# Laying out the first feed-forward weights in runs of 2 KB, with no waits between their pieces and DMA transposes, and loading the first y earlier

## What was changed

The weights `fc` lie in DRAM as 16 pieces of 4 blocks, each block 128 partitions by 512 float32, so that a partition's part of a block is one run of 2 KB (before: 8 KB per partition and piece). The waits that kept the pieces and the transposes apart are gone on both queues. `ASKED` asks for a piece every second chunk and goes on to 20, so that four pieces of `pj` are asked for inside the loop. `yload(0)` is moved to the first step of the last iteration, behind waits for the last readers of the buffer below it. TensorE runs 28 of 32 steps of the first two `pjs` ahead of the first two `wom`. In the start, three orders change: the load of chunks 6 and 7 waits for chunk 4, no longer for chunk 5; `bn(6)` comes ahead of `xrcopy(5)`; `xnorm0(8)` comes later on ScalarE.

```diff
-    fc_d = din("fc", [P, 8 * FF], F32)
+    fc_d = din("fc", [16, 4, P, FH], F32)
...
-        ASKED.append(min(ASKED[-1] + (2 if k >= 4 * (NS - 2) else k % 3 == 1), 16))
+        ASKED.append(min(ASKED[-1] + (2 if k >= 4 * (NS - 2) else 1 - k % 2), 20))
...
+                pjs(0, 0, 28)
+                pjs(1, 0, 28)
                 wom(0)
                 wom(1)
-                pjs(0, 0, 28)
-                pjs(1, 0, 28)
                 pjs(0, 28)
...
         for i in range(4):
             phi(1, "q", i)
-        if NX0 > 8:
-            xnorm0(8)
...
                 phi(s, "k", i)
+                if NX0 > 8 and s == 1 and i == 0:
+                    xnorm0(8)
...
         xrcopy(4)
+        bn(6)
         xrcopy(5)
-        bn(6)
...
         def fload(n):
             if n < 16:
-                wload(fc, fc_d, n * 2 * D, (n + 1) * 2 * D, d_fc[n])
+                e.dma_start(out=fc[:, n * 2 * D:(n + 1) * 2 * D].rearrange("p (a b) -> p a b", a=4),
+                            in_=fc_d[n].rearrange("a p b -> p a b")).then_inc(d_fc[n], 16)
...
                 qgm(ca + 1)
-                if ASKED[ca] < ASKED[ca + 1] and 8 < cn <= NCH:
-
-                    e.wait_ge(d_xt[(cn - 1) % 2], 16 * ((cn - 9) // 2 + 1))
                 for n in range(ASKED[ca], ASKED[ca + 1]):
                     fload(n)
...
         def yload(s):
             if s:
                 e.wait_ge(p_wo, 8 * s)
+            else:
+
+                e.wait_ge(v_at, NCH - 4)
+                e.wait_ge(v_k2, NCH - 4)
...
-        e.wait_ge(d_xb[1], 32)
+        e.wait_ge(d_xb[0], 32)
         for c in range(6, 8):
             xload(c)
...
                 if c - 3 < NCH:
-                    if ASKED[c - 12] < ASKED[c - 11]:
-
-                        e.wait_ge(d_fc[ASKED[c - 11] - 1], 16)
                     xturn(c - 3)
...
                 ystore(4 * (s - 1) + i)
+                if s == NS and i == 0:
+                    yload(0)
...
         xrload(1)
-        yload(0)
```

More of the change, by code:

```diff
@@ L131, in build_program @@
     OT = [sb(f"OT{i}", FH, F32, a_t2) for i in range(3)]
-    assert a_t2[0] <= a_t1[0]
+    assert a_t2[0] <= a_t1[0] and NS % 2 == 0
     RL = [sb(f"RL{i}", FH, BF16, a_t1) for i in range(2)]
@@ L1166, in _prep_host @@
         "wv": by_row(inputs["L0_attn_W_V"]), "wg": by_ft(inputs["L0_attn_W_g_w"]),
-        "wo": by_row(inputs["L0_attn_W_O"]), "fc": by_ft(inputs["L0_ffn_W_fc"]),
+        "wo": by_row(inputs["L0_attn_W_O"]), "fc": np.ascontiguousarray(by_ft(inputs["L0_ffn_W_fc"]).reshape(P, 16, 4, FH)
+                                   .transpose(1, 2, 0, 3)),
         "pj": by_row(inputs["L0_ffn_W_proj"]),
```

## The computation

```python
xn = layernorm(x)                            # x: (8, 4096, 1024)
# gated linear attention with decay, 8 heads of 64
q, k, v = phi(xn @ W_Q.T), phi(xn @ W_K.T), xn @ W_V.T    # phi(u) = elu(u) + 1
gamma = sigmoid(decay_log)
S = gamma * S + outer(k_t, v_t)              # scan over the tokens
z = gamma * z + k_t
out_t = (S . q_t) / (z . q_t + 1e-6)
y = out * sigmoid(xn @ W_g_w.T + W_g_b)
s = y @ W_O.T
# feed-forward with a spiking output
h = relu(xn @ W_fc.T) ** 2                   # 4096 features
u = h @ W_proj.T
spk = mean of 5 steps of: mem = 0.9*mem + u - (mem > 1); (mem_new > 1)
x + s * silu(spk)
```

## Where the time went without the edit

| | before |
|---|---|
| Time, median of 3 runs | 1259.48 us (1258.32 to 1262.28) |
| Profiled execution | 1258.03 us, span 1256.5 us on core 4 |
| TensorE busy | 1212.5 us, 96% |
| VectorE / ScalarE / GpSimd busy | 685.3 / 377.8 / 218.1 us |
| Share of the chain that ended last | TensorE 89%, DMA 6% |
| Busy TensorE, 0 to 100 us | 76.98 us |
| Busy TensorE, 100 to 340 us | 235.63 us of 240 |
| Busy TensorE, 340 to 380 us | 34.52 us of 40 |
| Busy TensorE, 380 to 1100 us | 716.45 us of 720 |

### One profiled run, no edit

One profiled execution on the slowest core, in us unless ns is written; L12 is line 12 of the kernel. 1 busy time (PEld: TensorE's weight loads), 2 busy tenths in 40 slices (PEclk: granted clock), 3 DMA queues, 4 the chain that ended last, 5 costly groups with the idle time before them and its releaser, 6 DMA issues.

```text
span 1256.5 us, 18083 instructions; the slowest of 8 cores (1250.0 to 1256.5 us)
## 1 busy us (share of the span) xinstructions
PE 1212.5 (96%) x6569; PEld 582.9 (46%) x6690; DVE 685.3 (55%) x1085; ACT 377.8 (30%) x640; POOL 218.1 (17%) x295
## 2 busy tenths in 40 slices
PE   5889999999989999999999999999999999999997
PEld 3545555555434444444444444444444444444444
DVE  4466666667617544653464355436544654564366
ACT  4666667643311131023103301320131023003200
POOL 3254454434101100110010011001100110010011
PEclk9999999999989999999999999999999999999999
DMA  8776667569972201220221012002201220121011
GB/s 163 200 170 168 161 169 167 121 151 162 177 155 67 68 17 51 68 66 2 68 68 51 34 51 85 18 34 67 68 17 51 68 68 1 68 68 51 1 51 59
DMA packets 66376, 105.12 MB, mean 84 GB/s; under 512 B 29681, under 2 KB 38258, under 8 KB 64242
## 3 DMA queue, kind: packets, MB, share of 16 engines
q1 hardware_dynamic: 59808, 81.94, 21.9%
q0 software_dynamic: 6336, 22.02, 11.0%
q10 hardware_dynamic: 146, 0.00, 0.0%
HBM read 90.31 MB, written 29.36 MB: 95 GB/s over the span
## 4 chain that ended last, share of the span: by engine, by line
PE 89%; DMA 6%; issue 2%; DVE 2%; ACT 1%; POOL 1%; SPq 0%; DVEq 0%; ACTq 0%; POOLq 0%
PE pb L375 35%; PE pb L356 33%; PE pb L273 10%; PE pb L404 4%; PE pb L286 3%; DMA YBF<-yb_s 2%; DMA XB<-x_tok 1%; DMA wv_sb<-wv 1%; DMA XRB<-XN 1%; PE pb L301 1%; DMA yb_s<-YB 1%; PE pb L322 1%; DMA fc_sb<-fc 1%; PE pb L333 1%; PE pb L293 0%
## 5 line engine op out<-in xcount | busy, mean ns | idle before, releaser
L375 PE MATMUL pb<-pj_sb,HF 128*128 128x512 bf16 x1976 | 443.9, 380 | 2.1
L356 PE MATMUL pb<-XRF,fc_sb 128*128 128x512 bf16 x1756 | 385.9, 379 | 1.9
L375 PEld LDWEIGHTS pb<-pj_sb,HF 128*128 128x128 bf16 x2016 | 197.6, 98 | 239.1 <-issue 2.2
L750 DVE TENSOR_TENSOR HF<-RL,pb 128x512 bf16<-128x512 bf16 x256 | 175.8, 687 | 232.5 <-ACT RL L593 232.5
L356 PEld LDWEIGHTS pb<-XRF,fc_sb 128*128 128x128 bf16 x1792 | 175.3, 98 | 211.4
L593 ACT ACTIVATE RL<-pb 128x512 bf16<-128x512 f32 x256 | 153.1, 598 | 322.6 <-PE pb L356 315.3
L1012 POOL TENSOR_TENSOR OT<-OT,XO 128x512 f32<-128x512 f32 x63 | 79.7, 1265 | 810.6 <-DVE OT L780 810.6
L765 DVE SCALAR_TENSOR_TENSOR AC<-pb,AC 128x512 bf16<-128x512 f32 x252 | 173.9, 690 | 7.6
L598 ACT ACTIVATE TG<-AC 128x512 bf16<-128x512 bf16 x63 | 39.6, 629 | 435.4 <-DVE AC L765 435.4
L761 DVE TENSOR_SCALAR AC<-pb 128x512 bf16<-128x512 f32 x63 | 43.5, 691 | 164.4 <-PE pb L375 164.4
L404 PE MATMUL pb<-wo_sb,YBF 128*128 128x512 bf16 x250 | 66.4, 387 | 5.6 <-DMA YBF<-yb_s 5.3
(11 more groups left out here) (95 smaller groups left out, 842.4 us busy)
## 6 DMA issues: line engine op xcount, KB each, us to landing
XB<-x_tok SPq DMA_DIRECT2D x32, 512.0 KB, 5.0
XO<-x_tok SPq DMA_DIRECT2D x64, 256.0 KB, 3.1
out<-OT SPq DMA_DIRECT2D x63, 256.0 KB, 2.2
fc_sb<-fc POOLq DMA_DIRECT2D x16, 512.0 KB, 7.7
pj_sb<-pj POOLq DMA_DIRECT2D x16, 512.0 KB, 24.2
XRF<-xr_s SPq DMA_DIRECT2D x7, 1024.0 KB, 4.7
xr_s<-XRB SPq DMA_DIRECT2D x4, 1024.0 KB, 4.8
xr_s<-XRA SPq DMA_DIRECT2D x4, 1024.0 KB, 5.8
```

The lines of the kernel that those rows point to most:

```text
L356: m = e.matmul(fbank(f), fc[:, (ft * 8 + dk) * P:(ft * 8 + dk + 1) * P], xr[:, dk * SW:(dk + 1) * SW], start=dk == 0, stop=dk == 7)
L375: m = e.matmul(bank[3 + n % 3], HF[:, ft * SW + t * CH:ft * SW + (t + 1) * CH], pj[:, ft * D + d * FH:ft * D + (d + 1) * FH], start=ft == ...
L750: e.tensor_tensor(out=HF[:, ft * SW:(ft + 1) * SW], in0=RL[f % 2][:], in1=fbank(f), op=ALU.mult)._wait_ge(a_rf, f + 1).then_inc(v_h, 1)
```

## Timing with the edit

Run time went down by 0.94%.

The changed kernel takes 1247.23 us (median of 4 runs, 1246.02 to 1249.42); beside it the kernel before took 1258.9 us. The ratio is 0.9906, with a 95% interval of 0.9887 to 0.9924: 11.7 us less, about 0.9%. The forecast was 1249 us, between 1244.5 and 1256. The profiled execution took 1247.47 us, with a span of 1245.9 us on core 4, which is also the core of the rows of before.

What follows compares the result with a forecast made beforehand. TensorE was taken to set the end, busy nearly without a break from the feed-forward-only stage, so gaps ahead count: 1259.5 - 8.3 - 2 = 1249 us, between 1244.5 and 1256.

Steps and rivals of the forecast that it cites:

- The gap: Behind all attention, first projection by the output weights: 5.3 us waiting for y plus 3 us of slowed clock, 8.3 us removed.
- the crowded stretch: After attention, DMA share 1.02 up to 365 us, four weight pieces queued at 331.40; moving them out should let needed pieces land.
- The term for the mutual waits: Near 78 to 94 us, pieces and DMA transposes no longer wait for each other: 2 of 3.3 us counted as won.
- the stall between 78 and 94 us: GpSimd stands 4.66 us for a DMA transpose; TensorE then waits 1.6 us for a buffer and 1.7 us for a transpose.
- the reordered start: Changed order in the starts of chunks 5 to 8, counted as nothing.
- The strongest way to the other side: 2 KB pieces beside transposes delay each of 12 by 1.7 us: 20 us, time 1271 us; chance of slower 0.06.

## Looking back

### Why the prediction was right, and which of its reasons was the main one

The main cause is one gap that closed. Behind the attention TensorE waited 5.3 us for the y of the first super tile, and its granted clock was 0.64 and 0.67 in the two stretches of 5 us there. From the first feed-forward group to the third output projection, with equal work between, the kernel before took 91.5 us (median of the cores), the changed one 85.0. The earlier request for weight pieces, with the waits between pieces and transposes gone, is enough to close it. With y asked for late and used first again, but the new schedule of the pieces kept, the kernel took 1244.6 us (0.990 of before) and that stretch 83.7 us; with the old schedule put back as well, and nothing else, 1256.3 us (1.000) and 94.7 us, with a wait for y of 9.6 us.

**The gap was priced rightly.** The prediction took 5.3 us for the wait and 3 us for the clock, 8.3 us in all. Before, the profiled core's stretch was 8.4 us longer than the 83.7 us that it takes without any wait. The stretch shrank by 7.4 us on the core that was profiled and by 6.5 us as a median; with y late and in the old order again it was 7.8 us (91.5 - 83.7). That the total fits owes something to luck: on the profiled core the gap gave less than its term (7.4 for 8.3 us) and the first stage more (3.1 for 2 us).

**Its reasons stood in the wrong order.** The prediction named the earlier load of y first, the two long groups ahead of its first use second, and four pieces moved out of the crowded stretch last, as a help to the others. The third, with the waits gone, does all of it by itself. The kernel before with the new order alone took 1250.5 us (0.995): five cores had no wait left there and took 83.7 us for the stretch, three waited up to 2.4 us for a piece of the second weights in the full queue. With early y alone it came to 0.995 too: the load went ahead of the stores of the last chunks, VectorE waited 4.5 us for such a store, and TensorE 3.3 us. In the changed kernel this costs 0.8 us on core 4, and 1.3 us in the median stretch. So a late y was one face of a full queue; whoever moved only y met the queue again at its stores. By the Trainium skill (DMA: Bandwidth & Descriptors, "Issuing engines are not separate DMA queues") what different engines issue runs on the same DMA engines. The trace agrees: y, issued by SyncE among GpSimd's pieces, took 22.2 us to land before, where the median of its eight loads was 4.0 us.

**Time won ahead of a full queue was given back.** With the waits gone but the old schedule, and y late and in the old order, the first stage ended 3.3 us sooner than before (first feed-forward group at 288.6 against 291.9 us, part of it scatter) and the stretch behind it took 3.2 us longer; TensorE started on y at 359.0 us in the median, before at 359.6. Where the queue sets the end, a faster stage ahead of it wins nothing.

**The term for the mutual waits was right in sum, and it missed their larger price.** The prediction counted 2 us for the stall between 78 and 94 us, and nothing for the reordered start. Three kernels with the first stage of before reached the first feed-forward group at 291.9, 290.0 and 290.8 us, four without the waits at 289.7, 289.0, 288.7 and 288.6: the means differ by 1.9 us, no more than the first three scatter. Of this 1.3 us were there at one and the same instruction near 60 us already (60.4 against 59.1), ahead of the first piece, where only the reordered start differs; some 0.6 us are left for the waits. So the first stage gave what was counted, but probably not where it was counted. And the waits had another price that the prediction did not see: put back into the changed kernel, they took it to 1258.4 us (1.001), because the denser schedule ran into them from its first piece (on the slowest core GpSimd stood 8.0 and 7.5 us, and TensorE waited 7.2 us behind it), and the first stage took 10.7 us longer. Removing them is what made the earlier pieces pay. A reading of the trace before shows what a wait costs with the schedule that it has, not with the one that the change brings.

**The strongest way to the other side did not come.** It was that each piece beside a transpose makes that transpose late, at 1.7 us for each of 12 pieces. In the changed kernel TensorE waited once for a transpose, 1.3 us on the profiled core and at most 1.8 us on any other; with runs of 8 KB and still no waits the kernel took 1246.6 us (0.993, an interval that overlaps the change's), with no such wait on the core profiled. Transposes did become somewhat later: into one of the two buffers the median landing was 3.1 to 4.7 us over the cores, 3.1 to 3.4 before, and TensorE hardly met it. The Trainium skill (DMA: Bandwidth & Descriptors, "Rules for kernel authors") says that a transpose next to ordinary DMAs needs nothing; that row is about correct data, it promises nothing of the time.

Not told apart: the line of the schedule asks for four pieces of the first weights sooner and also for four of the second weights inside the loop; they were only tried together. The changed kernel with nothing but the old schedule put back was not run, so the earlier pieces are shown to be enough, and not to be needed: the new order alone brought the median stretch to 83.7 us too, the early y alone to 87.6. The reordered start was not tried alone.

### What to carry to other kernels

When one transfer is late in a stretch where the DMA share stays at 1, look at everything queued in that stretch, not at that transfer: moving other traffic out of it closed the gap without touching the late load, while moving the load itself passed part of the wait on to the next user of the queue. Before pricing a wait that a change takes away, ask what the same change would make of it if it stayed; a wait that looks like 2 us can be what holds the schedule in place. And when a change has several parts that aim at one gap, expect each to take half of it or all of it alone: their gains don't add up.

### What the runs showed of the hardware that was not expected

- Runs of 2 KB instead of 8 KB in the source doubled the packets of the software queue (6,336 to 12,480) and lengthened GpSimd's request from 0.63 to 0.84 us, and neither the landing of a piece (median on the same core 9.5 us with 2 KB, 8.7 with 8 KB; over the eight cores the two overlap) nor the time told them apart.
- The granted clock after a wait of TensorE did not go by the length of the wait alone. On one core each, it stayed at 1.00 behind 2.2 us (new order alone), was 0.76 and 0.90 in two stretches of 5 us behind 3.3 us (early y alone), 0.64 and 0.67 behind 5.3 us (before), and 0.63, 0.50 and 0.85 in three behind 9.6 us (y late and old order, old schedule). Against the 83.7 us that the stretch takes without a wait, these four lengthened it by 2.4, 5.2, 8.4 and 12.5 us: beside the wait itself 0.2, 1.9, 3.1 and 2.9 us. But other cores break the order. Core 5 of the changed kernel, then core 2 of the kernel before with early y alone:

```profile
PE pb L356 <- DVE HF L750: 2.0, 1, 2.0
```

```profile
PE pb L356 <- DVE HF L750: 3.2, 1, 3.2
```

  The wait of 2.0 us was followed by a clock of 0.50 (1.2 of 2.4 GHz) from 330 to 332 us and cost 1.9 us beside itself; behind the wait of 3.2 us the clock stayed at 1.00, and it cost 0.2 us. Waits of 2.0 to 3.3 us cost either up to 0.2 us or 1.5 to 1.9 us more than themselves, and these runs do not show what decides.
- A store of 128 KB, with a median landing of 4.1 us, could take as long as a large load: in a full queue VectorE was held 4.5 us by one, and in the changed kernel the chain that ended last shows such a store for 17.9 us.
